# A decoder stack on one core: the setup of its weights becomes a strand of the plan, and the order is drawn anew

### What is the reference?

```python
def _ternary(w):                                   # layer 0, W1 and W2
    scale = jnp.maximum(jnp.mean(jnp.abs(w)), 1e-08)
    w_t = jnp.clip(jnp.round(w / scale), -1.0, 1.0)
    return w + jax.lax.stop_gradient(w_t - w)
...
def act_qdq(x):                                    # layer 1
    scale = jnp.maximum(jnp.max(jnp.abs(x)) / qmax, 1e-12)
    return jnp.clip(jnp.round(x / scale), -qmax - 1.0, qmax) * scale
def fixed_qdq_u16(x):
    scale = 1.0 / 65536.0
    return jnp.clip(jnp.round(x / scale), 0.0, 65535.0) * scale
...
x = act_qdq(x)
up = act_qdq(x @ lpbq_dequant(w_up).T)
gate = act_qdq(x @ lpbq_dequant(w_gate).T)
sig = fixed_qdq_u16(jax.nn.sigmoid(gate))
gate = act_qdq(gate * sig)
o = act_qdq(gate * up)
return o @ lpbq_dequant(w_down).T
```

### What does the change do?

The loads, the scaling, the ternary weights and their stores become the steps of a new strand "setup", whose order on each engine `plan` decides, with all others; steps that read a first load name it among what they come after. The key mask is loaded second on SyncE. The small weights of the Mamba block are issued from ScalarE, in two groups (the five that are read first have their own semaphore). The costs of DMA steps in the model are raised, `LANDING` lowered, and all of `LEANS`, `EVEN` and `PERIOD` replaced. In the quantised stage the clip of the rounded sigmoid moves from VectorE (`tensor_scalar` with minimum) to ScalarE (`Relu` of 65535 minus the value, the sign going into scale 3).

```diff
-HANDOVER, LANDING = 0.2, 5.0
+HANDOVER, LANDING = 0.2, 2.6
...
-    S.norm(1, "ln1", [Far("cross", "xload", 2), Far("scan", ("ub", NS // 2 - 1, 1), 2)])
+    S.norm(1, "ln1", [Far("cross", "xload", 2), Far("setup", "first", 0), Far("setup", "x1", 1)], [Far("scan", ("ub", NS // 2 - 1, 1), 2)])
...
-    add(0, "mask", DVE, 0.26, [Far("perceiver", "mload", 1), Far("perceiver", ("s", NE * NT - 1), 1)])
-    add(1, "mload", SYNC, 0.1, ["mask"])
+    add(0, "mask", DVE, 0.26, [Far("setup", "masks", 0), Far("perceiver", "mload", 1), Far("perceiver", ("s", NE * NT - 1), 1)])
+    add(1, "mload", SYNC, 1.0, ["mask"])
...
+def setup_steps(NE):
+
+    S = Steps()
+    add = S.add
+    add(0, "first", SYNC, 3.0)
+    add(1, "masks", SYNC, 1.2)
+    add(2, "tl", SYNC, 5.0)
+    add(3, "x1", SYNC, 0.9)
+    add(4, "ctl", SYNC, 4.0)
+    add(5, "cwl", SYNC, 4.5)
+    add(6, "wql", SYNC, 5.0)
+    add(7, "late", SYNC, 7.0)
+    add(8, "exp", SCALAR, 0.3, ["first"])
+    add(9, "neg", DVE, 0.2, ["exp"])
+    for i in range(2):
+        add(10 + i, ("abs", i), DVE, 2.15, ["tl"])
+        add(12 + i, ("all", i), POOL, 0.5, [("abs", i)])
+        add(13 + i, ("mean", i), DVE, 0.5, [("all", i)], [("floor", i)])
+        add(15 + i, ("scaled", i), SCALAR, 1.9, [("mean", i)])
+        add(17 + 3 * i, ("near", i), DVE, 2.5, [("scaled", i)], [("min", i)])
+        add(20 + 9 * i, ("ternary", i), POOL, 9.1, [("near", i)], [("less", i)])
+        add(30 + 9 * i, ("ts", i), SYNC, 0.6, [("ternary", i)])
+        add(24 + 2 * i, ("wq", i), SCALAR, 1.9, ["wql"])
+        add(27 + 2 * i, ("wqs", i), SYNC, 0.6, [("wq", i)])
+    add(28, "bq", DVE, 0.2, ["cwl"])
+    add(60, "pads", DVE, 1.0, [("ternary", 0), Far("keys", ("xks", NE - 1, 3), 0)])
+    return S.sorted()
...
-EVEN, PERIOD = 0.0031, 199
+EVEN, PERIOD = 0.0046, 198
 LEANS = {
...
-    "scan": Lean(37, {PE: -0.17, DVE: 0.44, SCALAR: 0.88, POOL: 3.18}),
-    "front": Lean(-13, {PE: -0.55, DVE: -0.12, SCALAR: 9.45, POOL: 26.14}),
-    "keys": Lean(81, {PE: 1.11, DVE: 0.71, SCALAR: 7.76, POOL: 14.41}),
-    "ahead": Lean(3561, {PE: 9.04, DVE: 62.84, SCALAR: 20.12, POOL: 42.01}),
+    "scan": Lean(-9, {PE: 0.07, DVE: 0.72, SCALAR: 0.8, POOL: 6.98}),
+    "front": Lean(-37, {PE: -1, DVE: -0.49, SCALAR: 6.0, POOL: 15.79}),
+    "keys": Lean(554, {PE: 20.92, DVE: -1, SCALAR: 2.28, POOL: 12.78}),
+    "setup": Lean(-204, {PE: 22.36, DVE: 0.25, SCALAR: 7.1, POOL: 14.51}),
+    "ahead": Lean(2790, {PE: 19.28, DVE: 50.06, SCALAR: 18.62, POOL: 40.33}),
...
-                e.tensor_scalar(tmp[p % 2], tmp[p % 2], RNE, 65535.0, ALU.subtract, ALU.min).then_inc(*F.inc(0, ("sm", p)))
-                g.wait_ge(*F.done(0, ("sm", p)))
-                e.scalar_tensor_tensor(gp, tmp[p % 2], 2.0 ** -16, gp, ALU.mult, ALU.mult).then_inc(*F.inc(0, ("si", p)))
+                e.scalar_tensor_tensor(gp, tmp[p % 2], 65535.0, gp, ALU.subtract, ALU.mult).then_inc(*F.inc(0, ("si", p)))
...
-                rounded(sl, 65536.0, s)
+                rounded(sl, 65536.0, ("sn", p))
+                g.wait_ge(*F.done(0, ("sn", p)))
+                e.activation(sl, sl, ACT.Relu, bias=top, scale=-1.0).then_inc(*F.inc(0, s))
...
+            for n in ("m_ln_g", "m_ln_b", "m_conv_w", "m_conv_b", "m_a_log"):
+                e.dma_start(W[n], I[n] if len(W[n].shape) == 2 else chunks(I[n])).then_inc(*weight_load[0].inc())
+            for r in range(3):
+                e.dma_start(W["m_w_x"][:, :, 2 * NS * r:2 * NS * (r + 1)], chunks(I["m_w_x"])[:, :, DR:DR + 2 * NS]).then_inc(*weight_load[8].inc())
...
...
-                if (strand, b, s) == ("cross", 0, "lw1"):
-                    g.wait_ge(*SG.at(0, ("ternary", 0)))
-                    e.dma_start(w1_dram, setup_w[0].rearrange("p (c n) -> p c n", c=ND)).then_inc(*ternary_store.inc())
```

More of the change, by code:

```diff
@@ L584, in decoder_kernel @@
         F = Strand(semaphore, "quantised", quantised_steps(B, NP, NF1), 1)
[L585 to L593, removed]
+        U = Strand(semaphore, "setup", setup_steps(NE), 1)
+        SD = Marks(semaphore("constants_vector_done"), [
+            "ident0", "rne", "half", "causal0", "ones", "rows0", "heads0", "heads", "sel0", "sel", "pads", "bf"])
+        SG = Marks(semaphore("constants_gpsimd_done"), ["ident", "causal", "vstage0"])
+        weight_load = [loads(f"weight_load{i}") for i in range(9)]
         w_in_load, setup_load, wq_load, wq_store, ternary_store, spill = (loads(n) for n in (
@@ L624, in decoder_kernel @@
         ident = sb(ctx, "ident", [P, P])
-        constants = sb(ctx, "constants", [P, 1 + NT])
-        rne, half = constants[:, 0:1], constants[:, 1:]
+        constants = sb(ctx, "constants", [P, 2 + NT])
+        rne, half, top = constants[:, 0:1], constants[:, 1:1 + NT], constants[:, 1 + NT:]
         amax5 = sb(ctx, "amax5", [P, B])
@@ L744, in scale @@
             return scales[:, n, 2:3], scales[:, n, 3:4]
-        order, place, before = plan((X, A, C, S, R, K, Q), 8, LEANS, EVEN, PERIOD)
-        psum = Psum(place, before, (R, S, C, A, X, K, Q))
+        order, place, before = plan((X, A, C, S, R, K, U, Q), 8, LEANS, EVEN, PERIOD)
+        psum = Psum(place, before, (R, S, C, A, X, K, U, Q))
         def f_banks():
@@ L1612, in sync_perceiver, with vector_setup @@
                 e.dma_start(slot_of(b, p)[0], pair_dram[b, p]).then_inc(*slot_load[(b * NE + p) % 3].inc())
+        def vector_setup(e, g, b, s):
+            k, i = (s, 0) if isinstance(s, str) else s
+            if k == "neg":
+                g.wait_ge(*U.done(0, "exp"))
+                e.tensor_scalar(a_neg[:], a_neg[:], -1.0, None, ALU.mult).then_inc(*U.inc(0, s))
+            elif k == "bq":
+                g.wait_ge(*weight_load[1].at(5))
+                e.tensor_scalar(W["c_bq"], W["c_bq"], HD0 ** -0.5, None, ALU.mult).then_inc(*U.inc(0, s))
+            elif k == "abs":
+                g.wait_ge(*setup_load.at(2))
+                e.tensor_reduce(w_stat[i][:, 0:1], setup_w[i], AX.X, ALU.add, apply_absolute_value=True).then_inc(*U.inc(0, s))
+            elif k == "mean":
+                g.wait_ge(*U.done(0, ("all", i)))
+                e.tensor_scalar(w_stat[i][:, 2:3], w_stat[i][:, 1:2], 1.0 / float(F0 * D), 1e-8, ALU.mult, ALU.max).then_inc(
+                    *U.inc(0, ("floor", i)))
+                g.wait_ge(*U.done(0, ("floor", i)))
+                e.reciprocal(w_stat[i][:, 3:4], w_stat[i][:, 2:3]).then_inc(*U.inc(0, s))
+            elif k == "near":
+                g.wait_ge(*U.done(0, ("scaled", i)))
+                e.tensor_scalar(ternary[i], ternary[i], RNE, 1.0, ALU.subtract, ALU.min).then_inc(*U.inc(0, ("min", i)))
+                g.wait_ge(*U.done(0, ("min", i)))
+                e.tensor_scalar(ternary[i], ternary[i], -1.0, None, ALU.max).then_inc(*U.inc(0, s))
+            elif k == "pads":
+                for of in range(2):
+                    g.wait_ge(*U.done(0, ("ternary", of)))
+                g.wait_all(pairs_stored)
+                for pr in x_probs:
+                    m = e.memset(pr[:, :, KEYS:PW], 0.0)
+                m.then_inc(*U.inc(0, s))
@@ new lines, in scalar_setup @@
+        def scalar_setup(e, g, b, s):
+            if s == "exp":
+                g.wait_ge(*weight_load[0].at(5))
+                e.activation(a_neg[:], W["m_a_log"], ACT.Exp).then_inc(*U.inc(0, s))
+            elif s[0] == "wq":
+                w = setup_wq[("a_wq", "p_wq")[s[1]]]
+                g.wait_ge(*wq_load.at(2))
+                e.activation(w, w, ACT.Copy, scale=HD ** -0.5).then_inc(*U.inc(0, s))
+            elif s[0] == "scaled":
+                i = s[1]
+                g.wait_ge(*SD.at(0, "rne"))
+                g.wait_ge(*U.done(0, ("mean", i)))
+                e.activation(ternary[i], setup_w[i], ACT.Identity, bias=rne[:], scale=w_stat[i][:, 3:4]).then_inc(*U.inc(0, s))
@@ new lines, in gpsimd_setup @@
+        def gpsimd_setup(e, g, b, s):
+            k, i = s
+            if k == "all":
+                g.wait_ge(*U.done(0, ("abs", i)))
+                e.partition_all_reduce(w_stat[i][:, 1:2], w_stat[i][:, 0:1], P, RADD).then_inc(*U.inc(0, s))
+            elif k == "ternary":
+                g.wait_ge(*U.done(0, ("near", i)))
+                e.tensor_tensor(ternary[i], ternary[i], setup_w[i], ALU.subtract).then_inc(*U.inc(0, ("less", i)))
+                g.wait_ge(*U.done(0, ("less", i)))
+                e.tensor_tensor(setup_w[i], setup_w[i], ternary[i], ALU.add).then_inc(*U.inc(0, s))
@@ new lines, in sync_setup, with weight @@
+        def sync_setup(e, g, b, s):
+            def weight(i, *which, broadcast=False):
+                for n in which:
+                    src = I[n].partition_broadcast(P) if broadcast else I[n] if len(W[n].shape) == 2 else chunks(I[n])
+                    e.dma_start(W[n], src).then_inc(*weight_load[i].inc())
+            if s == "first":
+                e.dma_start(x_in[0][:], I["x"][0].rearrange("(t p) d -> p t d", p=P)).then_inc(*x_load[0].inc())
```

(71 more changed lines are left out.)

153 lines of the change are left out of this document (57 added, 96 removed).

### What does the profiler show before the change?

One profiled execution on the slowest core, in us unless ns is written; L12 is line 12 of the kernel. 1 busy time (PEld: TensorE's weight loads), 2 busy tenths in 40 slices (PEclk: granted clock), 3 DMA queues, 4 the chain that ended last, 5 costly groups with the idle time before them and its releaser, 6 DMA issues.

```text
span 3716.0 us, 54074 instructions
## 1 busy us (share of the span) xinstructions
PE 3255.6 (88%) x20076; PEld 2462.2 (66%) x20076; DVE 2638.2 (71%) x3656; ACT 2234.9 (60%) x4997; POOL 1907.9 (51%) x1928
## 2 busy tenths in 40 slices
PE   3878889999999999999999999999998989869879
PEld 2656667777777777777777777777776767644338
DVE  3877878787878777878787878787877642214985
ACT  3546676666666666666666666666665645425552
POOL 1564565757575757575757575757575523110321
PEclk9889999999999999999999999999999999979989
DMA  4343222222222222222222122212122222210002
GB/s 141 95 111 91 65 69 69 69 67 72 67 72 67 72 66 73 66 72 64 75 65 74 63 76 64 74 61 78 62 74 67 78 75 73 85 32 1 0 0 83
DMA packets 343469, 253.42 MB, mean 68 GB/s; under 512 B 32552, under 2 KB 334840, under 8 KB 338600
## 3 DMA queue, kind: packets, MB, share of 16 engines
q1 hardware_dynamic: 343208, 249.97, 22.8%
HBM read 220.09 MB, written 29.80 MB: 67 GB/s over the span
## 4 chain that ended last, share of the span: by engine, by line
PE 57%; DVE 15%; POOL 11%; ACT 7%; issue 4%; DMA 3%; SPq 2%; POOLq 0%; DVEq 0%; ACTq 0%
PE banks L1015 8%; PE banks L1443 6%; PE banks L1111 4%; PE banks L1474 4%; PE banks L1484 4%; POOL x_attn L1581 4%; PE banks L831 3%; POOL a_attn L1374 3%; PE banks L1841 3%; PE banks L1446 3%; DMA cross_w<-w_ternary 3%; PE banks L1460 3%; DVE states L971 2%; PE banks L1127 2%; PE banks L1850 2%
## 5 line engine op out<-in xcount | busy, mean ns | idle before, releaser
L971 DVE TENSOR_TENSOR_SCAN states<-decay,states 128x1024 f32<-128x1024 f32 x256 | 636.2, 2504 | 2.4 <-ACT decay L985 2.1
L1581 POOL TENSOR_SCALAR x_attn<-x_attn,x_stat 128x333 f32<-128x333 f32 x512 | 353.2, 703 | 399.0 <-DVE x_stat L1518 398.8
L985 ACT ACTIVATE decay<-dtT,a_neg 128x255 f32<-128x255 f32 x1024 | 441.5, 498 | 109.7 <-DVE states L971 109.3
L1000 POOL TENSOR_TENSOR y_sum<-y_sum,states 128x512 f32<-128x512 f32 x256 | 329.4, 1287 | 285.6 <-DVE states L975 285.1
L1374 POOL TENSOR_SCALAR a_attn<-a_attn,a_stat 128x128 f32<-128x128 f32 (+1 forms) x512 | 351.5, 703 | 181.3 <-DVE a_stat L1244 181.3
L965 DVE TENSOR_TENSOR states<-uT,banks 128x1024 f32<-128x1024 f32 x256 | 309.0, 1213 | 85.0 <-POOL y_sum L1002 69.3
L1514 DVE TENSOR_REDUCE x_stat<-banks 128x2 f32<-128x666 f32 x256 | 216.5, 846 | 203.2 <-PE banks L1466 202.9
L1002 POOL TENSOR_TENSOR y_sum<-y_sum,states 128x512 f32<-128x512 f32 x256 | 326.0, 1273 | 20.1
L1564 ACT ACTIVATE x_attn<-banks 128x768 f32<-128x768 f32 x256 | 207.2, 809 | 209.6 <-PE banks L1474 208.8
L1474 PE MATMUL banks<-ident,x_attn 128*128 128x128 f32 x1536 | 222.7, 282 | 113.7 <-POOL x_attn L1581 54.2
L975 DVE TENSOR_TENSOR states<-states,banks 128x1024 f32<-128x1024 f32 x256 | 304.9, 1209 | 12.8 <-PE banks L952 12.6
(11 more groups left out here) (254 smaller groups left out, 7486.0 us busy)
## 6 DMA issues: line engine op xcount, KB each, us to landing
cross_w<-w_ternary SPq DMA_DIRECT2D x32, 1024.0 KB, 5.0
x_weight<-p_wk SPq DMA_DIRECT2D x136, 128.0 KB, 2.5
x_weight<-p_wv SPq DMA_DIRECT2D x136, 128.0 KB, 2.4
a_weight<-a_wq_scaled SPq DMA_DIRECT2D x128, 128.0 KB, 2.5
a_weight<-a_wk SPq DMA_DIRECT2D x128, 128.0 KB, 2.5
a_weight<-a_wv SPq DMA_DIRECT2D x128, 128.0 KB, 2.3
x_weight<-p_wq_scaled SPq DMA_DIRECT2D x128, 128.0 KB, 2.5
wo<-a_wo SPq DMA_DIRECT2D x16, 1024.0 KB, 5.8
```

The lines of the kernel that those rows point to most:

```text
L971: e.tensor_tensor_scan(f, d, f, 0.0, ALU.mult, ALU.add).then_inc(*S.inc(b, s))
L985: m = e.activation(decay[c // 2][:, c % 2, q, 1:T], dtT[b % 2][:, c, 1:T], ACT.Exp, scale=a_neg[:, c, 2 * n + q:2 * n + q + 1])
L1000: e.tensor_tensor(part_of, part_of, state[i][:, :, 0, :], ALU.add).then_inc(*S.inc(b, ("acc", n, i, 0)))
L1581: m = e.tensor_scalar(pr, pr, stat[:, 2, j:j + 1], 1.0, ALU.mult, ALU.mult)
```

### What were the times without the change?

| | |
|---|---|
| median of 3 runs | 3716.82 us (3709.24 to 3720.07) |
| the profiled execution | 3717.84 us, span 3716.0 us |
| busy: PE, PEld, DVE, ACT, POOL | 88%, 66%, 71%, 60%, 51% |
| PE by 40 slices, tenths | 3878889999999999999999999999998989869879 |
| granted PE clock, tenths | 9889999999999999999999999999999999979989 |
| chain that ended last | PE 57%, DVE 15%, POOL 11%, ACT 7%, DMA 3% |

### Faster or slower?

The edit saved 1.5% of the run time.

| | before | after |
|---|---|---|
| median of 4 runs | 3716.65 us | 3660.01 us (3657.28 to 3660.64) |
| the profiled execution | 3717.84 us, span 3716.0 us | 3660.19 us, span 3658.4 us |
| ratio, 95% interval | | 0.9849 (0.9832 to 0.9866) |

The kernel is 56.6 us faster. Neither the key mask's load nor the store of the ternary weights is on it. At the start stand ScalarE's loads, and then work on the ternary weights (the lines of L1687, L1664 and L1666); where their store stood, there are matmuls.

The account below looks back on a forecast made before the run. TensorE was taken to set the pace over most of the span, with the change acting mainly on the ramp. Gains of 25 + 12 + 5 = 42 us, and about nothing from the new order, gave 3675 us, range 3636 to 3706.

Parts of the forecast that it names:

- the early start: At the start of the ramp: loading the key mask second lets the first transpose start sooner, 25 us off the path.
- the ternary weights: Later in the ramp: made and stored earlier, their 8.99 us store leaves the chain; 12 of 25 us TensorE idle recovered.
- the clip: Quantised stage: each of eight pieces loses 1.68 us of VectorE, ScalarE gains about 2.86; little more than 5 us off.
- the new order: In the middle: work unchanged, so about nothing gained, though it could fall either way.
- When TensorE starts: At the kernel's start: ScalarE's issue of thirteen small loads gates it, so the first matmuls should begin near 11 us.
- The danger named: Over the middle's 2600 us: the new order drops TensorE's busy share from 92 to 90 per cent, costing 58 us.

### Why was the prediction right, and which of its terms were off?

The forecast was 3675 us (3636 to 3706), as 25 us for the early start, 12 us for the ternary weights, 5 us for the clip, and nothing for the new order. Measured were 3660.0 us against 3716.7 us. Direction and range held. Of the terms, the early start came out smaller and the ternary weights larger than forecast, one was missing, and the nothing of the new order is a sum of parts that cancel.

**The main cause of the 56.6 us** is where the one-time setup stands in the engines' orders while sequence 0 goes through. With the numbers and step costs of the old plan put back, and only the setup as a strand, the loads in order of need and the clip on ScalarE kept, the kernel took 3664.7 us, a ratio of 0.9854 where the whole change has 0.9849. In that kernel the first perceiver result was stored 43.6 us earlier than before and the last 49.1 us, and the clip gives the other 6 us behind it. Within the setup, the issue of the small loads from ScalarE was not run by itself.

- **The early start, forecast at 25 us: mis-sized, it was 15 us by itself.** The cause was named rightly: the first transpose waited by way of VectorE for the key mask, loaded nearly last. With that load alone moved, the transpose came 27 us earlier and the kernel took 3705.4 us, 14.9 us less. What the forecast took for granted is that nothing else stood close behind. VectorE's scaling of a bias vector, 0.17 us of work ahead of the first convolution, waited 15.87 us for a load issued late in the list. With this step moved too the kernel took 3692.9 us, 21.6 us less than before.
- **When TensorE starts, forecast near 11 us: it was later.** In the kernel after the first transpose comes at 14.23 us and the first projection at 16.52 us, since VectorE's order has the sign change of `a_neg` ahead of the norm, and that waits for ScalarE's exponential, which stands behind ScalarE's thirteen loads until 12.80 us. Up to the first x projection the whole change gained only 9.1 us (54.8 to 45.7 us): the making of the ternary weights stands there now. It pays later.
- **The ternary weights, forecast at 12 us: mis-sized, they were 17 to 24 us.** With them made and stored early, and the bias scaling moved behind the convolutions, the kernel took 3681.4 us, 39.0 us less than before. That is 24 us more than the mask's load gives alone, and 17 us more than the mask's load and the bias scaling give together; no run moves the ternary weights alone. The forecast looked at the store of 8.99 us and at TensorE's idle time between 200 and 400 us, and halved it. It left out that GpSimd made the weights for 18.2 us (215.7 to 233.9 us) straight ahead of the first cross attention's softmax, on the chain of the kernel before:

```profile
215.71 4.51 POOL x_attn L2104
...
229.36 4.50 POOL x_aT L2106
```

  Making them and storing them are 27 us of that chain. Between 200 and 400 us TensorE is busy 173.12 us in the kernel with the ternary weights early, 156.02 us with the mask's load alone, and 159.54 us with mask and bias scaling: 14 to 17 us came back in that window, more than the half that the forecast counted, and the rest outside it, which one window cannot show.
- **The clip, forecast at a little over 5 us: right in size.** A piece takes 11.26 us instead of 11.84 us, and the stage with all behind it 386.6 us instead of 392.5 us; with the old plan it is 386.3 us with the strand and the clip on ScalarE, and 392.5 us without them. ScalarE's four passes set the pace now, as forecast. The two paces of the forecast, 11.4 and 11.8 us, make only 3 us of eight pieces; the rest it gave to the first and last piece without working it out. In the kernel before, the first piece's clip alone held VectorE for 3.20 us.
- **The new order, forecast at about nothing: right in sum, and that in part by luck.** The new order, against the old one with the same strand, has the first perceiver result 12 us earlier (575.9 to 563.7 us) and the last 3 us (3274.4 to 3271.8 us). TensorE's busy share in the middle stayed where it was (916.51 and 916.89 of 1000 us), which hid that a sequence takes 187.6 us there instead of 186.0 us: the lead over the kernel before falls from 55.8 us at the first store to 37.0 us at the thirteenth, and is 51.7 us at the last. The danger named, a fall of that share, was real: with the old steering numbers and the new step costs it fell to 872.63 of 1000 us and the kernel took 3805.4 us. The new numbers and costs without the strand took 3720.5 us, some 38 us more than the old ones without it.
- **Missing from the forecast: the other places that the strand gives**, 10 to 12 us. With the old plan, the strand is 16 us ahead of the setup at fixed places with mask and ternary weights early; 6 us of that are the clip. Ten are there by the first store of a perceiver result. Which of its steps brings them was not taken apart.

So the sum reads 15 for the mask, 24 for bias scaling and ternary weights, 6 for the clip and 10 for the other places, 55 us of 56.6 us. Each term is what a kernel gained over the one ahead of it, good to about 5 us; in another order the same steps could share the gain otherwise.

What stays open is why the middle gets longer in three of the kernels: a little in the kernel after, and much with old numbers on new costs and with new numbers and costs without the strand. The runs show by how much, but which step of the orders holds TensorE up was not traced.

### What carries over to other kernels?

In an engine that works strictly in order, a setup step with a late operand holds up all that stands behind it, however small it is. List for each one-time step what it waits for and when that lands, and expect that removing the latest wait shows the next one; the gain is the distance to the second latest, not to zero. One-time work that stands on the chain of the first item can cost most of its length once, even if the engines have idle time all around it: 27 us of chain here, of which 17 to 24 us came off. The steering numbers of a planned order are not safe to carry to other step costs or other steps: here, with the strand, old numbers on the new costs took some 142 us more than the new numbers, and without the strand the new numbers with their own costs took some 38 us more than the old ones with theirs, while old numbers with old costs stood up to the new strand. Measure after each such change. And follow the lead item by item, at a store that every item makes: the busy share of the engine that sets the pace did not show a middle that had grown 1.6 us longer for each sequence.

### What did the runs show of the hardware?

Some of VectorE's small operations became long while GpSimd ran its passes over two tensors. In the kernel with the mask's load, the bias scaling and the ternary weights moved, on the old plan, the timeline reads:

```profile
34.71 4.50 POOL L2104 TENSOR_TENSOR x_attn<-x_attn,wo 128x2048 f32<-128x2048 f32 x1 [10.73 <-issue]
...
35.06 4.18 DVE L2048 TENSOR_SCALAR c_bq_sb<-c_bq_sb 128x2 f32<-128x2 f32 x1
```

The scaling of 128x2 values took 4.18 us, and 0.17 us in the kernel with the mask's load alone moved; it ended at 39.24 us, as GpSimd's pass did (39.21 us). A cast and a copy of 96x256 and 32x256 values, behind the first x projection, took 4.16 and 4.47 us there beside two such passes, and 0.29 and 0.22 us with the mask's load alone moved. In the kernel after, the two clamps of 128x2048 took 1.23 us each without such a pass beside them, and 5.13 and 5.40 us with it. The Trainium skill, page "SBUF — State Buffer", section "SBUF: two separate sides", says that GpSimd shares one pair of ports with VectorE, where VectorE's operation runs in its two-port mode or reads two inputs from SBUF, and that the pair is a lock: the one that starts first has it for the whole instruction and the other waits. The trace agrees, in the end of the small operation with the pass of 4.50 us; which mode the operation ran in, no run here shows.

The three loads of `m_w_x` took 1.61 us to issue from SyncE in the kernel before and 3.50 us from ScalarE in the kernel after, where both queues were issuing at once; the thirteen small loads were issued by 12.80 us instead of 10.24 us. No run has one queue silent with these loads on ScalarE, so the reason is not shown.
